# Adaptive layernorm, attention and experts on eight cores: another order of TensorE's work in the opening, and the residual product moved into it

**Profiler page.** The page is one execution under the profiler, slowest core; times in us unless marked ns, Lnnn a source line. Parts: engine busy times, 40 slices in busy tenths (PEclk is TensorE's granted clock), DMA queues, the critical chain, the costliest instruction groups (busy, mean ns, idle before and its releaser), DMA issues.

```text
span 155.9 us, 3369 instructions; the slowest of 8 cores (154.8 to 155.9 us)
## 1 busy us (share of the span) xinstructions
PE 150.0 (96%) x979; PEld 138.8 (89%) x979; DVE 105.0 (67%) x230; ACT 98.3 (63%) x174; POOL 64.0 (41%) x50
## 2 busy tenths in 40 slices
PE   6899999999999999999999999999999999999983
PEld 6798988898998989988898998899999999999983
DVE  0346546972067620576269847799999999999963
ACT  3536565479376595866596265976888886856220
POOL 2112093399999599999999100000000000000400
PEclk9999999999999999999999999999999999999999
DMA  3999999999996000499995008999999200000001
GB/s 50 202 303 319 326 336 318 341 315 328 325 367 229 11 0 0 128 335 296 296 321 211 0 6 196 296 306 323 342 323 367 83 0 0 0 4 0 0 2 38
DMA packets 8338, 29.78 MB, mean 191 GB/s; under 512 B 1024, under 2 KB 1664, under 8 KB 7808
## 3 DMA queue, kind: packets, MB, share of 16 engines
q1 hardware_dynamic: 8032, 29.30, 58.8%
q10 hardware_dynamic: 288, 0.26, 0.7%
HBM read 29.43 MB, written 0.13 MB: 190 GB/s over the span
## 4 chain that ended last, share of the span: by engine, by line
PE 84%; DVE 5%; DMA 5%; issue 2%; ACT 1%; SPq 1%; POOL 0%; DVEq 0%; ACTq 0%; POOLq 0%
PE bank L1206 6%; PE bank L1207 6%; PE bank L1215 6%; DMA x_rest<-x 5%; PE bank L945 5%; PE bank L947 5%; PE bank L946 5%; PE bank L1049 5%; PE bank L1050 5%; PE bank L1056 5%; PE bank L999 5%; PE bank L1030 5%; PE bank L1228 4%; PE bank L1072 3%; PE bank L973 3%; PE bank L1236 3%
## 5 line engine op out<-in xcount | busy, mean ns | idle before, releaser
L705 DVE TENSOR_TENSOR gu_lo<-gu,we_hi 128x768 fp32r<-128x768 f32 x24 | 26.2, 1094 | 0.0
L476 POOL TENSOR_TENSOR down<-down,gates 128x768 f32<-128x768 f32 x1 | 1.9, 1851 | 58.0 <-PE bank L1215 58.0
L547 ACT ACTIVATE we_hi<-gu 128x768 fp32r<-128x768 f32 x32 | 25.3, 846 | 0.0
L1206 PE MATMUL bank<-we_hi,h_hi 128*128 128x384 f32 x64 | 22.8, 356 | 0.0
L1207 PE MATMUL bank<-gu_lo,h_hi 128*128 128x384 f32 x64 | 21.6, 338 | 0.0
L406 POOL TENSOR_TENSOR probs<-probs,row_inv 128x512 f32<-128x512 f32 x16 | 16.4, 1052 | 4.7 <-DVE row_inv L728 4.7
L1215 PE MATMUL bank<-we_hi,h_lo 128*128 128x384 f32 x64 | 16.4, 338 | 0.0
L659 ACT ACTIVATE ht_hi<-bank 128x384 fp32r<-128x384 f32 x15 | 7.4, 491 | 14.1 <-PE bank L1228 14.0
L732 DVE TENSOR_TENSOR pt_lo<-bank,pt_hi 128x512 fp32r<-128x512 f32 x16 | 10.7, 688 | 7.5 <-ACT pt_hi L510 7.3
L890 DVE SCALAR_TENSOR_TENSOR hidden<-bank,routing,silu_g 128x96 f32<-128x96 f32 x64 | 15.8, 313 | 0.0
L502 ACT ACTIVATE probs<-bank,neg_max 128x512 f32<-128x512 f32 x16 | 11.0, 687 | 7.6 <-DVE neg_max L723 7.6
(11 more groups left out here) (141 smaller groups left out, 363.3 us busy)
## 6 DMA issues: line engine op xcount, KB each, us to landing
gu<-experts SPq DMA_DIRECT2D x16, 768.0 KB, 14.7
down<-experts SPq DMA_DIRECT2D x16, 384.0 KB, 14.9
wvo<-wvo SPq DMA_DIRECT2D x4, 1024.0 KB, 10.7
wqk<-wqk SPq DMA_DIRECT2D x7, 512.0 KB, 10.5
wmod_b<-wmod SPq DMA_DIRECT2D x1, 768.0 KB, 9.5
wqk<-wqk SPq DMA_DIRECT2D x2, 256.0 KB, 7.7
wmod_shift_a<-wmod SPq DMA_DIRECT2D x1, 256.0 KB, 5.7
wmod_scale_a<-wmod ACTq DMA_DIRECT2D x1, 256.0 KB, 5.9
```

The costliest lines, as they stand in the source:

```text
L547: nc.scalar.activation(we_hi[n % EARLY][:, part, :], gu[n % PLACES][:, part, :], ACT.Copy).then_inc(we_hi_done[part], 1)
L705: nc.vector.tensor_tensor(gu_lo[n % PLACES][:, part, :], gu[n % PLACES][:, part, :], we_hi[n % EARLY][:, part, :].bitcast(F32), ALU.subtra ...
L1206: nc.tensor.matmul(bank_cols, h2_hi[:, c, :], we_hi[n % EARLY][:, part, cols], start=(c == 0), stop=False)
```

**Timings so far.**

- time, median of 3: 158.35 us (157.73 to 161.81)
- time of the profiled execution: 157.4 us
- its span: 155.9 us (cores 154.8 to 155.9)
- PE busy: 150.0 us, 96%
- DVE, ACT, POOL busy: 67%, 63%, 41%
- chain that ended last: PE 84%, DVE 5%, DMA 5%, issue 2%, ACT 1%

**Computes.**

```python
mod = (silu(c) @ wmod).reshape(2, 6, 1, 256)
sa, ca, ga, sb, cb, gb = (mod[:, i] for i in range(6))
ga, gb = (sign(g) * max(abs(g), 0.25) for g in (ga, gb))
h = layernorm(x) * (1 + ca) + sa
x = x + ga * attention(h, Wqkv, Wout)        # 16 heads of 128, softmax
h = layernorm(x) * (1 + cb) + sb
x = x + gb * experts(h)                      # 64 experts of 96, top 8, silu(gate) * up, down
```

**Modification.** The two transposes of the core's own tokens stand in front of the shift columns. The scale columns are computed one half at a time, each half in a bank of its own (head_bank and bank 3) with its own signal, and ScalarE works half by half: scale column, then that half of h_own. The shift columns go to wide_bank[1]. The residual product stands behind the scale columns and waits for the load of x_own; the idle products there are 2 instead of 5, and those at the start 13 instead of 14. The gate row goes to head_bank instead of out_bank, so the query of group 2 waits until VectorE has copied it. Between mixing and value of group 0 there is no product any more.

```diff
--- before.py
+++ after.py
@@ -45,7 +45,7 @@
 SHIFT_A, SCALE_A, GATE_A, SHIFT_B, SCALE_B, GATE_B = range(MODS)
 ALL_HEADS = range(GH)
 EARLY_HEADS, LATE_HEADS = ALL_HEADS[:3], ALL_HEADS[3:]
-WARM, WARM_QUERY = 14, 5
+WARM, WARM_QUERY = 13, 2
 COL = 64
 
 
@@ -199,7 +199,7 @@
         gate_b_bank = bank[3]
         v_half_bank = (bank[6], bank[0])
         gate_bank, up_bank, ht_bank, down_bank, logit_bank = bank[0:2], bank[2:4], bank[4:6], bank[6], bank[7]
-        shift_bank, scale_bank = out_bank, head_bank
+        shift_bank, scale_bank, gate_a_bank = wide_bank[1], (head_bank, bank[3]), head_bank
         tail_bank = (logit_bank, gate_bank[0])
 
 
@@ -570,12 +570,12 @@
             act.wait_ge(shift_a_ready, 1)
             nc.scalar.activation(cols_a[:, 0:DC, :], column_view(shift_bank, 1), ACT.Copy).then_inc(cols_a_done, 1)
             act.wait_ge(one_ready, 1)
-            act.wait_ge(scale_a_ready, 1)
-            nc.scalar.activation(cols_a[:, DC:2 * DC, :], column_view(scale_bank, 1), ACT.Identity,
-                                 bias=one_col[:, 0:1]).then_inc(cols_a_done, 1)
-            act.wait_ge(cols_a_done, 2)
             for c in range(DC):
+                act.wait_ge(scale_a_ready, c + 1)
+                nc.scalar.activation(cols_a[:, DC + c, :], scale_bank[c][:, 0:2], ACT.Identity,
+                                     bias=one_col[:, 0:1]).then_inc(cols_a_done, 1)
                 act.wait_ge(xt_own_ready, c + 1)
+                act.wait_ge(cols_a_done, c + 2)
                 nc.scalar.activation(h_own[:, c, :], bank[c][:, 0:P], ACT.Identity, scale=cols_a[:, DC + c, 0:1],
                                      bias=cols_a[:, c, 0:1]).then_inc(h_own_done, 1)
             q_copy(0)
@@ -807,7 +807,7 @@
             maximum(0, 3)
             invert(0, 2)
             invert(0, 3)
-            copy_gate(0, out_bank[:, 0:DIM])
+            copy_gate(0, gate_a_bank[:, 0:DIM])
             for g in range(HG):
                 for j in range(GH):
                     pt_low(g, j)
@@ -946,6 +946,14 @@
                 nc.tensor.matmul(dst, hi, moving_lo, start=False, stop=False)
                 return nc.tensor.matmul(dst, lo, moving_hi, start=False, stop=stop)
 
+            def scale_column(i):
+
+                pe.wait_ge(wmod_scale_loaded, 16)
+                for c in range(DC):
+                    last = nc.tensor.matmul(scale_bank[i][:, 0:COL], wmod_scale_a[:, 0, c, i * P:(i + 1) * P], silu_c[:, c, 0:COL],
+                                            start=(c == 0), stop=(c == DC - 1))
+                last.then_inc(scale_a_ready, 1)
+
             def columns(dst, w, mods, loaded, ready):
 
                 pe.wait_ge(loaded, 16)
@@ -968,6 +976,8 @@
                 else:
 
                     pe.wait_ge(o_lo_done, g - 2)
+                if g == 2:
+                    pe.wait_ge(rows_copied, 1)
                 for j in range(GH):
                     for c in range(DC):
                         last = nc.tensor.matmul(head_bank[:, j * P:(j + 1) * P], wq_of(g, c, j), h_own[:, c, :],
@@ -1108,7 +1118,7 @@
 
             def residual():
 
-                pe.wait_ge(rows_copied, 1)
+                pe.wait_ge(x_own_loaded, 16)
                 nc.tensor.matmul(out_bank[:, 0:DIM], ident[:], x_own[:], start=True, stop=False)
 
 
@@ -1116,13 +1126,15 @@
             pe.wait_ge(zeros_ready, 1)
             for _ in range(WARM):
                 nc.tensor.matmul(bank[0][:, 0:P], h_own[:, 0, :], h_own[:, 0, :], start=True, stop=True)
-            pe.wait_ge(silu_c_done, 1)
-            columns(shift_bank, wmod_shift_a, 1, wmod_shift_loaded, shift_a_ready)
-            columns(scale_bank, wmod_scale_a, 1, wmod_scale_loaded, scale_a_ready)
             pe.wait_ge(ident_ready, 1)
             pe.wait_ge(xn_done, 1)
             for c in range(DC):
                 nc.tensor.transpose(bank[c][:, 0:P], xn[:, 0, c * P:(c + 1) * P], ident[:]).then_inc(xt_own_ready, 1)
+            pe.wait_ge(silu_c_done, 1)
+            columns(shift_bank, wmod_shift_a, 1, wmod_shift_loaded, shift_a_ready)
+            for i in range(DC):
+                scale_column(i)
+            residual()
             for _ in range(WARM_QUERY):
                 nc.tensor.matmul(bank[4][:, 0:P], ident[:], ident[:], start=True, stop=True)
             first_query()
@@ -1140,7 +1152,7 @@
             scores(0, 3)
             pe.wait_ge(wmod_gate_loaded, 16)
             for c in range(DC):
-                last = gate_row_part(out_bank, wmod_gate_a[:], c)
+                last = gate_row_part(gate_a_bank, wmod_gate_a[:], c)
             last.then_inc(rows_ready, 1)
             for g in range(HG - 2):
                 for j in range(GH):
@@ -1149,9 +1161,7 @@
                 query(g + 2)
                 mixing(g)
 
-                if g == 0:
-                    residual()
-                else:
+                if g > 0:
                     output(g - 1, LATE_HEADS, o_hi_done, o_lo_done, g)
                 value(g)
                 query_key(g + 2)
```

**Predicted.** The prediction took the other tokens' load to bound the opening and TensorE's residual product group 0. Gains of 0.05 and 0.43 us less a 0.05 us wait, 0.43 us off 158.35 us, gave 157.9 us, range 157.2 to 158.8.

**Outcome.** Change in run time: +0.8%.

| | before | changed |
|---|---|---|
| time, median | 157.8 us (157.31 to 161.81, 14 runs) | 158.94 us (158.08 to 160.03, 14 runs) |
| ratio to before | 1 | 1.008, 95% interval 1.0061 to 1.0098 |
| spans of the eight cores, profiled execution | 154.8 to 155.9 us | 154.7 to 157.6 us |
| start of the first query, mean of eight cores | 10.32 us | 10.14 us |
| start of query_key, mean (latest core) | 13.16 us (13.6) | 13.28 us (15.34) |

Executions in a slower state of the chip, among them those of 161.58 and 161.81 us before, are left out of the ratios and of the counts of core spans.

The account below looks back on a forecast made before the run.

Parts of the forecast that it names:

- The prediction's sum: Whole kernel: 0.05 us from the opening + 0.43 from group 0 - 0.05 for a wait = 0.43 us gained.
- the gain should last: After group 0: TensorE is full nearly to the end, so the gain of 0.43 us reaches the end.
- the term of the sum that was mis-sized: Group 0, between mixing and value: the residual product holds TensorE from 39.94 to 40.37 us; removing it gains 0.43 us.
- gave 0.05 us back as a wait of value for ScalarE's copy: Group 0: value's second half needs ScalarE's copy of the last mixing; perhaps 0.05 us returns as a wait.
- the 0.60 us that was borrowed from the copy of another tile: Group 0: ScalarE's copy of the last mixing put at some 0.6 us, as the opening's 512-column copy, plus the signal.
- right that there is nothing to be had: Opening, up to the first query_key product: the change is given a gain of 0.05 us.
- the first query could start earlier by at most half a microsecond: Opening: halved scale columns, earlier transposes and three fewer idle products start the first query at most half a microsecond earlier.
- the other tokens' load sets the start of query_key: Opening: the x_rest load lands at 9.47 us; statistics, normalisation and transposes follow, and query_key starts at 13.60 us.
- The rival named, a fall of the clock: Ahead of the first query: TensorE idles, clock falls from 2.4 to 1.2 GHz; held unlikely, over 2% slower given 0.04.
- The price that the prediction put on it, 161.5 us: First query and query_key: roughly 4 us of products take about twice as long at 1.2 GHz, giving near 161.5 us.
- The forecast of 0.3% less: Whole kernel: a gain of 0.43 us, 0.3% of 158.35 us, which gives 157.9 us.

Follow-up runs that it names:

- a sixth variant: The changed kernel with a wait for y and 32 satisfied waits behind TensorE's last product; ratio to before 1.0103 (1.0067 to 1.014).

**Why the prediction was wrong.**

**The main cause of the result lies at the other end of the kernel.** The change moved the fetch of TensorE's last instruction block, 16,384 bytes by DMA, from just ahead of the last product to somewhere behind it. The prediction's sum ended at TensorE's last product and put nothing for what stands behind it: "the gain should last" was the step that failed. Where the fetch comes about 1.3 us behind the last product it meets the final store of y: two of the 32 landings of the store's halves come 0.8 to 1.7 us late, and SyncE waits for the last. In the profiles of the two kernels and of five variants (56 cores; a sixth variant is left out, as waits of its own end last there), the 12 cores with a fetch 1.25 to 1.34 us behind the last product took 3.78 to 4.52 us from there to the end of the span; the 44 others took 2.77 to 3.25 us. On each of the 12 the first of the two late landings came 0.90 to 1.15 us behind the end of the fetch, and the fetch itself took 0.90 to 1.69 us: the later it ended, the later the landing. Sixteen waits that were long satisfied, put behind TensorE's last product in the changed kernel, brought the fetch forward to between 0.25 us ahead and 0.44 us behind, and the ratio to before from 1.008 to 0.9994 (0.9959 to 1.0028), with the same opening. Three idle products in the changed kernel, one where the residual product had stood and two late in the experts, brought the fetch to 1.27 to 1.30 us behind on seven of eight cores: 1.0075 (1.004 to 1.0109), timed beside the kernel with the sixteen waits, and 61 of 80 core spans of 156.5 us or longer. In neither did the fetch land where it was meant to, so what is shown rests on where it was measured. In the changed kernel only some cores are hit, two of eight in its profile, but the slowest of eight counts. An estimate from 20 executions of the kernel before: 1.0 to 1.7 us added at random to one core in four moves the median of the slowest core from 156.2 to about 157.2 us; 157.4 us was measured.

Two things do not fit a loss from the store alone. The slowest core of the changed kernel's profile, 157.6 us, took 2.80 us from the last product to the end and was late by the load described under the opening; a core with a late store, 157.0 us, came second. And the changed kernel with its four idle products back took 2.8 us there on all eight cores of its profile, but took 1.0043 of the time before (1.001 to 1.0075).

The Trainium skill, page "Runtime: NRT & Kernel Launch", section "Instruction fetch mechanics", says that instructions are refilled in blocks of 16 KiB through a DMA queue of the sequencer's own and that the cost of crossing a block is mostly hidden. The trace agrees on the size (16,384 bytes on q8, nine times per core) and on hidden for the blocks inside the kernel: from 17 us on, core 0 of either kernel has no idle stretch of TensorE over 0.2 us within 5 us of one of the eight earlier fetches. At the end, under the final store, the block cost 1.0 us or more. The Trainium skill, page "DMA: Bandwidth & Descriptors", section "Queues, rings and completion order", says that a DMA engine drains a whole packet of one row before it turns to another. Two late landings, one for each half of the store, beside 30 punctual ones, and a late remainder of 8.1 KB of the store's 131,072 bytes, fit one engine of sixteen that is held; which engine it was is not in the records.

**The residual product: the term of the sum that was mis-sized.** The prediction took 0.43 us for its removal from group 0 and gave 0.05 us back as a wait of value for ScalarE's copy. The wait is 0.35 us: value's first half is through 0.9 us behind its start, at 40.24 us, but the copy of the last mixing takes 0.78 us, not the 0.60 us that was borrowed from the copy of another tile, starts 0.26 us behind value and ends at 40.38 us, and the second half follows at 40.58 us (41.48 - 0.9). Residual and value together took 2.22 us, value alone takes 2.14 us: 0.08 us of the 0.43. From the start of query_key to the last product it is 139.48 us before and 139.46 us after, so even this is within what one core differs from another. With an idle product of the same length put back, the stretch stayed at 139.46 to 139.49 us on seven of eight cores. The residual had been standing in a wait; it was free there.

**The opening: right that there is nothing to be had, silent on what could be lost.** The prediction said that the first query could start earlier by at most half a microsecond and that the other tokens' load sets the start of query_key. The first query started 0.18 us earlier in the mean (10.32 to 10.14 us), and query_key did not follow: 13.16 us against 13.28 us. What the prediction did not name is the second half of the query weights as a bound beside the tokens. On one core it landed at 13.13 us and held the query for 1.79 us. In the five profiles with the new order at full clock the query's second half starts 1.18 to 2.92 us behind its first on 10 of 40 cores, and 0.89 to 0.97 us behind it on the 30 others and on all 16 cores of the two profiles with the old order. The latest start of query_key differed from profile to profile of the kernels with the new order at full clock (15.34, 14.11, 13.99, 14.61, 13.81 us; the two with the old order 13.60 and 13.56 us). That this is a cost of the new order is not shown: the kernel with the 16 waits has the same opening, had cores at 14.61 and 14.16 us, and took the time of before. Its interval leaves room for up to 0.3%.

**The rival named, a fall of the clock, did not occur.** The granted clock of the changed kernel is 0.998 to 1.000 on all cores, and the kernel before with the fewer idle products took 0.9995 of the time. The danger itself is real: with 1.5 to 2.4 us of idle time ahead of the shift columns the clock fell to 1.2 GHz on seven of eight cores, and the kernel took 3.6% longer, the length of the waits that made the idle time included. The price that the prediction put on it, 161.5 us, is 0.4 us short of its own terms: 157.9 and about 4 us doubled are 161.9 us.

**The range.** The sum looked at the path of one core. The time is the maximum of eight cores, and what makes one core in four late by 1.0 to 1.7 us moves it by about 1 us (the estimate above), while no row of the median core changes. The sum also started too high: 158.35 us was the median of three times, one of them 161.81 us, and the median of 14 is 157.8 us. The forecast of 0.3% less would be 157.4 us from there, so the miss of the change is larger than 158.94 against 157.9 us.

What stays open: what places the last fetch. 16 instructions fewer in the kernel before left it where it was, 14 fewer in the changed kernel moved it, 12 more in two gaps moved it to the worst place, and it differs between cores of one run. Open too is how much of the 0.8%, if any, is the opening's: the kernel with the four idle products back and the slowest core of the changed kernel's profile speak for some, the kernel with the 16 waits for 0.3% at most. A third source of late cores is not the change's: on one core each of four profiles, one of them of the old order, the way from query_key to the last product is 0.4 to 1.1 us longer than on the others.

**What to carry to other kernels.**

Before a product is moved out of a full engine's stage, look at what the engine would wait for next: a product that stands in another engine's latency is free where it is. When a kernel on several cores gets slower and its stages do not, compare the cores one by one, the head and the tail of each apart, before the stages are searched. In the tail look at the DMA view for an instruction fetch beside the last store, and try to move it with a few waits behind the last product, timing it each time, as here its place did not follow from the number of instructions.

**What was not expected of the hardware.**

- An instruction fetch of 16,384 bytes, 0.90 to 1.69 us long, delayed two landings of a concurrent store by 0.8 to 1.7 us on 12 of 12 cores, and with them the whole store. On five cores where it came between 0.25 us ahead of and 0.44 us behind the last product no single landing was late, but the issue of the store's second half took up to 0.4 us longer.
- A wait on a semaphore that is long satisfied costs TensorE's sequencer 0.106 us when many stand in a row (24 of them from 6.81 to 9.27 us).
- In the opening TensorE was idle for 1.5 to 2.4 us between busy stretches at 2.4 GHz, and on seven of eight cores the clock then fell to 1.2 GHz; on the eighth, idle for 2.1 us, it did not. Idle stretches of up to 1.2 us at the same place in the other profiles, and of 1.79 us in the first query of one core, left it at 2.4 GHz.
